# Single-row fetches of the Sync engine: another pace per block, other steps, and offsets loaded 32 at a time

### What does this kernel compute?

```python
h = relu(layernorm(x))
feat = relu(h @ W_pool + b_pool)
w = edge_weight / max(segment_sum(edge_weight, dst), EPS)[dst]
neigh = segment_max(feat[src] * w[:, None], dst)          # first phase: one row per edge
rst = h @ W1_self + neigh @ W1_neigh + b1
h2 = relu(rst / max(norm(rst), EPS))
neigh2 = segment_sum(h2[src] * w[:, None], dst) / max(deg, 1)   # second phase
out = x + relu(h2 @ W2_self + neigh2 @ W2_neigh + b2)
```

### What does the change do?

The constant 36 rows a block gives way to a table: 28 rows a block in blocks 7 to 36 of the first phase, 40 in every other block of both phases. The steps that use such rows follow from the table: 27 in the first phase and 30 in the second, where there were 26 and 26. The offsets of the rows are loaded from SBUF into registers 32 at a time rather than 16. GpSimd has five gathers fewer.

```diff
-SB = 36
 NGP = 2
+RLP = 32
+PACE = [[28 if phase == 0 and 7 <= b < 37 else 40 for b in range(NB)] for phase in range(2)]
+DUE = [[sum(pace[:b]) for b in range(NB + 1)] for pace in PACE]
 def sync_step(phase, m):
-    b = (P * (m + 1) + SB - 1) // SB + 1
+    b = min(b for b in range(NB + 1) if DUE[phase][b] >= P * (m + 1)) + 1
     return [t for t in range(T * b + 8, T * b + 12) if (phase, t) not in AAT and (phase or t not in XAT)][0]
-ROWS_SP = [(phase, sync_step(phase, m)) for phase in range(2) for m in range(26)]
-NRP = 26
+NRP = [len([b for b in range(NB - 2) if DUE[phase][b] // P < DUE[phase][b + 1] // P]) for phase in range(2)]
+ROWS_SP = [(phase, sync_step(phase, m)) for phase in range(2) for m in range(NRP[phase])]
...
             def fetch_rows(phase, b):
-                for q in range(SB * b, min(SB * (b + 1), P * NRP)):
-                    k, p = phase * NRP + q // P, q % P
+                for q in range(DUE[phase][b], min(DUE[phase][b + 1], P * NRP[phase])):
+                    k, p = phase * NRP[0] + q // P, q % P
...
-                    if p % RL == 0:
-                        ahead[:] = [sp.alloc_register(f"prow{k}_{p + r}") for r in range(RL)]
-                        sp.load(ahead, IX[len(ROWA) + k:len(ROWA) + k + 1, p:p + RL])
-                    at = sp.snap(ahead[p % RL], donate=True)
+                    if p % RLP == 0:
+                        ahead[:] = [sp.alloc_register(f"prow{k}_{p + r}") for r in range(RLP)]
+                        sp.load(ahead, IX[len(ROWA) + k:len(ROWA) + k + 1, p:p + RLP])
+                    at = sp.snap(ahead[p % RLP], donate=True)
```

### What does the profiler show before the change?

The page is one execution under the profiler, slowest core; times in us unless marked ns, Lnnn a source line. Parts: engine busy times, 40 slices in busy tenths (PEclk is TensorE's granted clock), DMA queues, the critical chain, the costliest instruction groups (busy, mean ns, idle before and its releaser), DMA issues. The chain is left out here.

```text
span 3926.0 us, 77378 instructions
## 1 busy us (share of the span) xinstructions
PE 3304.6 (84%) x15331; PEld 1712.3 (44%) x15331; DVE 2975.2 (76%) x6666; ACT 1410.0 (36%) x3970; POOL 2900.6 (74%) x3075
## 2 busy tenths in 40 slices
PE   4266664499999999997568999999999999999946
PEld 3254442244444444443333444444444444444424
DVE  6477786588888888887457788888888888888834
ACT  5344553333333333333453333333333333333310
POOL 7777676677777777777667777777777777777766
PEclk8665665599999999998568999999999999999965
DMA  7365333344444444343543444444444444444447
GB/s 205 104 181 151 105 118 115 116 115 124 126 123 113 125 113 126 112 124 116 138 112 115 126 125 125 128 126 127 126 131 125 132 120 133 120 133 121 126 135 196
DMA packets 295191, 503.52 MB, mean 128 GB/s; under 512 B 70452, under 2 KB 212276, under 8 KB 269876
## 3 DMA queue, kind: packets, MB, share of 16 engines
q1 hardware_dynamic: 183636, 294.22, 22.5%
q0 software_dynamic: 98016, 200.98, 20.5%
q10 hardware_dynamic: 13056, 3.37, 0.7%
HBM read 260.30 MB, written 237.99 MB: 127 GB/s over the span
## 5 line engine op out<-in xcount | busy, mean ns | idle before, releaser
L621 POOL DMA_INDIRECT G<-h_tab,SRC x1411 | 1331.3, 944 | 442.3 <-issue 285.6
L621 POOL DMA_INDIRECT G<-feat_tab,SRC x1364 | 1293.8, 949 | 458.7 <-issue 275.0
L752 ACT ACTIVATE pM<-G,EW 128x128 f32<-128x128 f32 x1440 | 533.0, 371 | 1090.6 <-issue 787.0
L998 DVE TENSOR_SCALAR CP<-pH,kcode 128x1024 bf16<-128x1024 bf16 x1225 | 912.7, 745 | 2.4
L752 ACT ACTIVATE pT<-G,EW 128x128 f32<-128x128 f32 x1335 | 492.2, 370 | 877.4 <-issue 588.5
L998 DVE TENSOR_SCALAR U<-pR,kcode 128x1024 bf16<-128x1024 bf16 x735 | 547.9, 745 | 8.3 <-PE pR L1193 3.0
L1191 PE MATMUL pC<-CP,A 128*128 128x512 bf16 x1274 | 484.3, 380 | 9.0 <-DVE CP L998 8.7
L1165 PE MATMUL pH<-CP 128*128 128x98 bf16 x1563 | 299.0, 359 | 227.0 <-DVE CP L953 227.0
L1192 PE MATMUL pC<-CP,A 128*128 128x512 bf16 x1274 | 484.0, 380 | 0.0
L1191 PE MATMUL pM<-CP,A 128*128 128x512 bf16 x1176 | 446.6, 380 | 8.5 <-DVE CP L998 8.1
L1192 PE MATMUL pM<-CP,A 128*128 128x512 bf16 x1176 | 446.5, 380 | 0.0
(11 more groups left out here) (187 smaller groups left out, 4029.2 us busy)
## 6 DMA issues: line engine op xcount, KB each, us to landing
scan<-S SPq DMA_DIRECT2D x97, 1032.0 KB
scan<-S SPq DMA_DIRECT2D x97, 1024.0 KB
GP<-feat_tab SPq DMA_DIRECT2D x3328, 0.5 KB
GA<-h_tab ACTq DMA_DIRECT2D x3328, 0.5 KB
GP<-h_tab SPq DMA_DIRECT2D x3328, 0.5 KB
GA<-feat_tab ACTq DMA_DIRECT2D x3200, 0.5 KB
G<-h_tab,SRC POOLq DMA_INDIRECT x1411
G<-feat_tab,SRC POOLq DMA_INDIRECT x1364
```

Source lines behind the costliest of these rows:

```text
L621: pool.indirect_dma_start(out=dst, out_offset=None, in_=table, in_offset=bass.IndirectOffsetOnAxis(ap=idx, axis=0)).then_inc(s, 16)
L752: act.activation(scaled(t), v, ACT.Copy, scale=EW[:, t:t + 1]).then_inc(s_mul, 1)
L998: dve.tensor_scalar(HOT[phase][:, k % NHOT, :], sources(phase).bitcast(BF16), kcode[:, j:j + 1], None, ALU.is_equal).then_inc(s_o2, 1)
```

### How fast was the old version?

| what | value |
|---|---|
| time of the profiled execution | 3927.67 us |
| its span | 3926.0 us |
| TensorE busy | 3304.6 us (84%) |
| VectorE busy | 2975.2 us (76%) |
| GpSimd busy | 2900.6 us (74%) |
| ScalarE busy | 1410.0 us (36%) |
| GpSimd gathers into G, first and second phase | 1364 and 1411, 949 and 944 ns each |
| GpSimd busy, 330 to 480, 480 to 650, 650 to 880 us | 108.26, 112.12, 163.31 us |
| TensorE busy, same stretches | 100.97, 99.93, 151.41 us |
| TensorE busy, 1100 to 1500 us (first phase) | 395.73 of 400 us, granted clock 0.99 |
| TensorE busy, 2300 to 2800 us (second phase) | 496.49 of 500 us, granted clock 1.00 |

### What did the forecast say?

The Sync engine's in-order program was taken to bound the early first phase, TensorE the rest. Of at most about 72 us of waits there, 40 us were counted as gain and nothing for the second phase: 3893 us, range 3868 to 3920.

### What happened to the run time?

About level: a run takes 0.19% more time than it did.

The changed kernel takes 3940.77 us (median of 32 runs, 3936.15 to 3946.03); the kernel before took 3932.8 us beside it. The ratio is 1.0019, 95% interval 1.0014 to 1.0024: slower by 8 us, where 40 us less was forecast. The profiled execution has a span of 3936.2 us, before 3926.0.

A forecast was written before the change was run, and what follows sets the result against it.

The forecast's parts named there:

- the early blocks of the first phase: First phase, 330 to 880 us: 28 rows give the late Sync engine five spare microseconds a block, counted as 40 us gained.
- 40 us of a possible 72: First phase: row waits of 42.7 us plus store waits of 29.5 us, at most about 72 us; 40 us counted.
- no term, with a small risk: Second phase: 40 rows with 1.25 loads a block take about what the block's rows take now, so no time was counted.
- TensorE is busy over 98% of the time: Rest of the first phase and the second: TensorE is busy over 98% at full clock.
- four gathers saved buy nothing: Second phase: the four gathers that the change saves there gain no time.
- 15 to 15.7 us for 40 rows: Second phase, Sync engine: 40 rows plus 1.25 loads a block, about equal to the 15.45 us of now.
- the range of 1.3 to 2 us: Sync engine: assumed cost of one load of 32 offsets, used for the second phase's blocks.
- The rival named beforehand: Second phase: doubled load cost puts Sync about 0.5 us a block behind, GpSimd swallows early gain, 3945 us; slower 0.06.
- within 0.2%: Whole kernel: outcome class of a time within 0.2% of the kernel before, chance 0.07; faster had 0.87.

### Why was the prediction wrong?

**The cause of the outcome.** The change gains 32 us in the first phase and loses 39.5 us in the second. In the second phase 40 single rows a block make the Sync engine's program longer than a block of 16 steps. Between 2300 and 3600 us the engine stores a block every 18.61 us instead of every 17.93, rows arrive late, ScalarE waits 63.3 us for them where it had not waited at all, and the phase takes 1949.4 us instead of 1909.9. With 36 rows a block put back in the second phase alone it takes 1909.8 us and the kernel 3896.37 us, 0.9918 of the kernel before (0.9901 to 0.9935): the loss comes and goes with that pace. With 36 rows and an added load of offsets of 1.51 us about once a block, which moves no other data, 31 us are lost again, so a longer program is enough. With 38 rows nothing is lost (3892.3 us). Open is how the 0.68 us a block divide: 0.46 us of them are the time of eight row issues that took 1.7 to 5.9 us each, 31.9 us in all, which the kernels with 36 rows don't have.

**Right: the early blocks of the first phase.** The prediction said that the Sync engine, which issues the rows and stores in order, was the late one there, and that 28 rows would free it: 40 us of a possible 72. The first phase ended 32 us earlier; the waits for rows fell from 42.7 to 3.5 us, those for stores out of the list, and the first pick of TensorE began at 724.0 instead of 762.4 us. This term was a little too large. The pick's 38 us had shrunk to 32 by the end of the phase; what took the rest stays open. 40 rows behind block 37 are not it: with 36 there too the first phase ended at 1839.9 us and the kernel took 3896.46 us, the same as with 40.

**Wrong: "no term, with a small risk" for the second phase.** This is the step that failed: 39.5 us stood where nothing was put. The prediction read that TensorE is busy over 98% of the time there and that four gathers saved buy nothing, which is true; the kernel with 38 rows has two of them and gains at most 4 us. But it closed the account of the Sync engine with a comparison of unlike things. It built 15 to 15.7 us for 40 rows (its terms give 14.8 to 15.7) out of 0.33 us a row and 1.25 loads of 1.3 to 2 us, and set that against 15.45 us measured for 36 rows. By the same formula the 36 rows come to 36 x 0.33 + 2.25 x 1.3 = 14.8 us; the measured 15.45 had 0.65 us that the formula lacks. Put like against like, four rows more are 1.3 us more, and the loads give almost nothing back: 2.25 of 1.28 us are 2.88 us, 1.25 of 2.20 us are 2.75. That is 1.2 us more a block. The price of the load was mis-sized too: 2.20 us is above the range of 1.3 to 2 us, though not the double of one of 16.

**The slack was never read.** What decides is whether the added time fits. The trace of before had the answer in the Sync engine's own waits: 39.0 us for the combines between 2300 and 3600 us, in 73 blocks, so 0.53 us a block. With the prediction's own prices the program grows by 0.05 us a block if a load of 32 takes 1.3 us and by 0.94 us if it takes 2; it fits only up to a load of about 1.7 us. With the measured 2.20 us it grows by 1.2 us and exceeds the slack by 0.6. (The stores show 0.68. The match is partly chance, as the long issues are in the 0.68 and not in the 1.2.) The prediction took TensorE's 98% for proof that no other engine was near its limit. Two engines can be: the Sync engine had 3% of slack.

**The rival named beforehand** was this mechanism: the engine falls behind by half a microsecond a block, rows come late in the second phase, 3945 us. Its place and mechanism came out. That its time came near the 3940.77 us measured is luck: it leaned on a load of 32 offsets costing twice one of 16 (measured 1.7 times), and it gave the early gain away to GpSimd, which did not happen; the real sum is 32 us gained against 39.5 us lost. Slower had a chance of 0.06, and a ratio of 1.0019 lies just inside "within 0.2%", which had 0.07. The size of the load does matter, the other way round: the changed kernel with loads of 16 took 3992.41 us, 1.0164 of the kernel before where the change has 1.0019; by the median prices each block then has 0.45 us more of loads.

**Why the loss is 39.5 us and not more.** 0.68 us a block over 98 blocks would be 67 us. Steps use rows that were issued one and a half to two and a half blocks earlier, so the engine can first fall behind without anyone waiting. The trace shows how far. The second phase begins at 1839.1 us, and the first late row comes at

```profile
2787.82 0.37 ACT L754 ACTIVATE pT<-GP,EW 128x128 f32<-128x128 f32 x1 [3.29 <-DMA GP<-h_tab]
```

By then the Sync engine has stored 43 blocks, the last of them 28 us later after the start of the phase than in the kernel before. 67 less 28 is the loss, near enough. No run changed this lead by itself. It also means that the long row issues may decide: without their 0.46 us a block the rest, 0.22 x 98, about 22 us by this estimate, would stay within the lead.

### What carries over to other kernels?

An engine that only issues DMAs shows no busy time; its load is read from its own waits. Divide its wait for the loop (here for the combines) by the number of rounds: that is all that may be added to its program for good, and what exceeds it is paid in every round once the buffers' lead is used up. Where a wait of such an engine is put down to a semaphore that rises all the time, ask when the value that it needs was reached. When a build-up from single prices is compared with a measured row, build the old case by the same formula too. And where one number is set by stretches, as here by 28, 36, 38 and 40 rows a block, change it in one stretch at a time: a gain of 32 us and a loss of 39.5 us looked like no effect.

### What did the hardware show that was not expected?

The price of a load from SBUF into registers grows with the number of registers: 1.28 us for 16, 1.51 us for 20, 2.20 us for 32, about 0.35 us and 0.058 us for each (medians). The Trainium skill, "DMA: Bandwidth & Descriptors", section "Latency and other measured facts", gives a floor of about 600 ns for such a load. The traces don't contradict it, since every load here was above it (shortest 1.14 us), but they show that a larger load saves little: 0.08 us a row with 16, 0.07 us with 32.

Some loads are far slower than the median, at steady distances. In the second phase of the kernel before one about every 72 us took mostly 2.7 to 3.8 us, in the changed kernel one about every 73 us mostly 3.8 to 4.8 us, with 36 rows in the second phase one about every 143 us, and with 40 rows and loads of 16 one about every 38 us. They come on loads that wait for no semaphore as well as on those that do. Why stays open.

A load whose registers nobody reads was not in the compiled kernel (77174 instructions with it and without it). Such a load is no way to lengthen a program.

With 40 and with 38 rows a block and loads of 32 offsets, single row issues lasted up to 5.9 and 7.0 us in the second phase, where the median is 0.23 us. In the changed kernel this is one of them:

```profile
3007.81 0.35 SPq L524 DMA_DIRECT2D scan<-S  x1
3008.22 0.46 SPq L551 DMA_DIRECT2D own_tab<-F  x1
3008.72 1.11 SPq L547 DMA_DIRECT2D U<-h_tab  x1
3009.93 20.99 SPq L540 DMA_DIRECT2D GP<-h_tab  x40
...
L540 SPq DMA_DIRECT2D GP<-h_tab x1: 5414/5414/5414, 3009.9 to 3009.9; - x1
```

The first row behind three large transfers in a row took 5.4 us to issue, and the 40 rows 21.0 us instead of the usual 16. The DMA engines were 93% busy between 3009 and 3015 us. The kernel before (longest issue 1.3 us), that with 36 rows in the second phase, and that with 40 rows and loads of 16 have none longer than 1.4 us. Why stays open. They aren't needed for late rows, since the kernel with loads of 16 lost most without any, and they don't suffice: with 38 rows 13 of them, 61 us in all, cost nothing. But in the changed kernel they are most of what a block is too long by.
